# Query/key rows stored in six slots and loaded over 48 partitions at once, with the gate loads issued by ScalarE and the maximum rows by two engines

### What does this kernel compute?

```python
def _L0_attn_ref(x, Wqkv, bqkv, Wo, bo):
    H = 16; hd = D // H
    qkv = (x @ Wqkv.T + bqkv).reshape(B, H, S, 3 * hd)
    q, k, v = jnp.split(qkv, 3, axis=-1)
    scores = jnp.einsum('bhsd,bhtd->bhst', q, k) * (1.0 / math.sqrt(hd))
    attn = jax.nn.softmax(scores, axis=-1)
    vals = jnp.einsum('bhst,bhtd->bhsd', attn, v).reshape(B, S, D)
    return vals @ Wo.T + bo

def _L0_ffn_ref(u, centroids, expert_biases, Wr, br, Ws, bs):   # 16 experts, 2 chosen per token
    s = jax.nn.softmax(u @ centroids.T + expert_biases, axis=-1)
    topk_vals, topk_idx = jax.lax.top_k(s, 2)
    g_topk = jnp.sum(jax.nn.one_hot(topk_idx, N_r) * topk_vals[..., None], axis=-2)
    xe = jnp.einsum('bsd,eod->bseo', u, Wr) + br
    routed = jnp.einsum('bse,bseo->bso', g_topk, xe)
    shared = (jnp.einsum('bsd,eod->bso', u, Ws) + jnp.sum(bs, axis=0)) / N_s
    return u + routed + shared

xn = _layernorm(x)
x = x + _L0_attn_ref(xn, ...) * _silu(_L0_ffn_ref(xn, ...))
# then layer 1: a convolution, a state-space scan, a top-1 expert network
```

### Which lines change?

A store now writes all six slots of its kind, in three DMAs instead of one that writes three slots; the scratch in DRAM has six slots per kind. A load takes all 48 partitions in one DMA, where there were three. `WT` is 4 instead of 1: the rows for the fixed operands keep the order of a whole sequence, so that kinds 0 and 3 are also one DMA with 1 KB pieces, where there were twelve with 256 B pieces, and the fixed operand is read from them with a stride of 16 elements instead of 4. GpSimd's reordering copies change their strides in the same way. The gate store and all gate loads are issued by ScalarE instead of SyncE, the first three loads of a window at slots 55, 57 and 61 instead of 52, 54 and 57. Of the four small DMAs of maximum rows per tile, SyncE issues the first two at its slot, and ScalarE the other two.

```diff
--- before.py
+++ after.py
@@ -32,7 +32,7 @@
 RING = 2
 RTL = 4
 RTX = RTL * P
-WT = 1
+WT = 4
 WX = WT * P
 WIN = 64
 UNITS = TILES * NU
@@ -238,7 +238,7 @@
 
 
         gate_dram = nc.dram_tensor("gate_scratch", (2, NE0, S), F32).ap()
-        qk_dram = nc.dram_tensor("qk_scratch", (2, 4, 3, P, S), BF16).ap()
+        qk_dram = nc.dram_tensor("qk_scratch", (2, 4, NROW // HD, P, S), BF16).ap()
         k_dram = nc.dram_tensor("k_scratch", (INNER, KPAD), F32).ap()
         ea_dram = nc.dram_tensor("ea_scratch", (INNER, NST), F32).ap()
         xs_dram = nc.dram_tensor("xs_scratch", (2 * TOKENS, D + 1), F32).ap()
@@ -477,33 +477,23 @@
 
             def store_rows(K, kind):
                 sp.wait_ge(split_step, 14 * K + (4, 11, 7, 14)[kind])
-                sp.dma_start(qk_dram[K % 2, kind].rearrange("n p s -> p n s"),
-                             (parts, parts2)[kind // 2][:, kind % 2, :, :]).then_inc(rows_stored[kind], 16)
+                of = (parts, parts2)[kind // 2][:, kind % 2]
+                for at, a, b in (((0, 0, 3), (3, 0, 2), (5, 0, 1)), ((0, 0, 3), (3, 1, 3), (5, 2, 3)))[kind % 2]:
+                    sp.dma_start(qk_dram[K % 2, kind, at:at + b - a].rearrange("n p s -> p n s"),
+                                 of[:, a:b, :]).then_inc(rows_stored[kind], 16)
 
             def load_rows(n, kind):
                 if n >= RING:
                     sp.wait_ge(ex_psum, NU * RTL * (n - RING + 1))
-                sp.wait_ge(rows_stored[kind], 16 * (n + 1))
-                m, base = (QT, KT)[kind % 2], HALF * (kind // 2)
-                for at, a, b in (((0, 0, 3), (3, 0, 2), (5, 0, 1)), ((0, 0, 3), (3, 1, 3), (5, 2, 3)))[kind % 2]:
-                    r0, r1 = base + HD * at, base + HD * (at + b - a)
-                    of = qk_dram[n % 2, kind, a:b].rearrange("n (d j) s -> (n d) j s", d=HD)
-                    if kind in (0, 3):
-                        for w in range(RTL // WT):
-                            sp.dma_start(woven(m, r0, r1, n, w), of[:, :, WX * w:WX * w + WX]).then_inc(rows_loaded[kind][n % RING], 16)
-                    else:
-                        sp.dma_start(ring(m, r0, r1, n), of).then_inc(rows_loaded[kind][n % RING], 16)
-
-            def gates_in(K, i):
-                n = 8 * K + i
-                if n >= 3:
-                    eo = 2 * ((n - 3) % 8) + 1
-                    sp.wait_ge(ff_psum, NX * ((n - 3) // 8) + eo + 2)
-                if i == 0:
-                    sp.wait_ge(gate_stored, 16 * K + 16)
-                sp.dma_start(xg[n % 3][:, :, :],
-                             gate_dram[K % 2, 2 * i:2 * i + 2, :].rearrange("e s -> (e s)").partition_broadcast(P))\
-                    .then_inc(gate_loaded[n % 3], 16)
+                sp.wait_ge(rows_stored[kind], 3 * 16 * (n + 1))
+                m, r0 = (QT, KT)[kind % 2], HALF * (kind // 2)
+                of = qk_dram[n % 2, kind].rearrange("n (d j) s -> (n d) j s", d=HD)
+                if kind in (0, 3):
+                    for w in range(RTL // WT):
+                        sp.dma_start(woven(m, r0, r0 + NROW, n, w), of[:, :, WX * w:WX * w + WX])\
+                            .then_inc(rows_loaded[kind][n % RING], 16)
+                else:
+                    sp.dma_start(ring(m, r0, r0 + NROW, n), of).then_inc(rows_loaded[kind][n % RING], 16)
 
             def zero_rows(n):
                 if n == 0:
@@ -514,20 +504,20 @@
 
             for G in SLOTS:
                 k, l = divmod(G, WIN)
+                t = TPB * k + l // NU - 1
+                if l % NU == 4 and 0 <= t < TILES:
+                    sp.wait_ge(ms_emptied, filled("nm", t))
+                    for h in (0, 1):
+                        x0 = P * (t % RTL) + BLK * h
+                        sp.dma_start(ring(QT, NMROW, AROW, t // RTL)[:, :, x0:x0 + BLK],
+                                     nmT[12 * h:12 * h + 12, :]).then_inc(nm_rows, 16)
                 if 0 <= k + 1 < B:
                     for kind, stored, loaded in ((0, 29, 33), (2, 35, 38), (1, 41, 43), (3, 46, 49)):
                         if l == stored:
                             store_rows(k + 1, kind)
                         if l == loaded:
                             load_rows(k + 1, kind)
-                    if l == 49:
-                        sp.wait_ge(ms_emptied, filled("gT", k + 1))
-                        sp.dma_start(gate_dram[(k + 1) % 2], gT[(k + 1) % 2][0:NE0, :]).then_inc(gate_stored, 16)
-                    if l in (52, 54, 57):
-                        gates_in(k + 1, (52, 54, 57).index(l))
                 if 0 <= k < B:
-                    if l in (10, 18, 22, 30, 35):
-                        gates_in(k, 3 + (10, 18, 22, 30, 35).index(l))
                     if l in (13, 61):
                         zero_rows(2 * k + l // 61)
             sp.wait_ge(ms_emptied, filled("back", B - 1))
@@ -670,7 +660,7 @@
                 if step == 0:
                     pool.wait_ge(ms_emptied, filled(("q", "k")[side], K))
                     if K:
-                        pool.wait_ge(rows_stored[side], 16 * K)
+                        pool.wait_ge(rows_stored[side], 3 * 16 * K)
                     pool.tensor_copy(h, f[:, :]).then_inc(split_step, 1)
                 elif step == 1:
                     pool.wait_ge(split_step, n)
@@ -685,7 +675,7 @@
             def reorder(K, side, part):
                 pool.wait_ge(split_step, 14 * K + 7 * side + 4)
                 if K and part == 0:
-                    pool.wait_ge(rows_stored[2 + side], 16 * K)
+                    pool.wait_ge(rows_stored[2 + side], 3 * 16 * K)
                 to_form, of_form = ((BY_HEAD, BY_TOKEN), (BY_TOKEN, BY_HEAD))[side]
                 pool.tensor_copy(parts2[:, side, part, :].rearrange(to_form, q=TPB // WT, s=BLK),
                                  parts[:, side, part, :].rearrange(of_form, q=TPB // WT, s=BLK)).then_inc(split_step, 1)
@@ -896,7 +886,7 @@
             def rows_in(t, kinds):
                 n = t // RTL
                 for kind in kinds:
-                    parts_in = 3 * RTL // WT if kind in (0, 3) else 3
+                    parts_in = RTL // WT if kind in (0, 3) else 1
                     pe.wait_ge(rows_loaded[kind][n % RING], parts_in * 16 * (n // RING + 1))
 
             def max_unit(n):
@@ -1294,6 +1284,17 @@
                 act.wait_ge(ms_filled, filled(what, n))
                 act.copy(to, of).then_inc(ms_emptied, 1)
 
+            def gates_in(K, i):
+                n = 8 * K + i
+                if n >= 3:
+                    eo = 2 * ((n - 3) % 8) + 1
+                    act.wait_ge(ff_psum, NX * ((n - 3) // 8) + eo + 2)
+                if i == 0:
+                    act.wait_ge(gate_stored, 16 * K + 16)
+                act.dma_start(xg[n % 3][:, :, :],
+                             gate_dram[K % 2, 2 * i:2 * i + 2, :].rearrange("e s -> (e s)").partition_broadcast(P))\
+                    .then_inc(gate_loaded[n % 3], 16)
+
             for G in SLOTS:
                 k, l = divmod(G, WIN)
                 now, nxt, was = 0 <= k < B, 0 <= k + 1 < B, 0 <= k - 1 < B
@@ -1308,9 +1309,9 @@
                 if l % NU == 3 and 0 <= t < TILES:
                     wait(act, nm_rows, NH * 16 * t)
                     emptied("nm", t, nmT[:, :], MSb[0:3 * NU, 0:P])
-                if 4 <= l % NU < 4 + NH and 0 <= t < TILES:
-                    h = l % NU - 4
-                    if h == 0:
+                if l % NU in (4, 5) and 0 <= t < TILES:
+                    h = l % NU - 2
+                    if h == 2:
                         act.wait_ge(ms_emptied, filled("nm", t))
                     x0 = P * (t % RTL) + BLK * h
                     act.dma_start(ring(QT, NMROW, AROW, t // RTL)[:, :, x0:x0 + BLK],
@@ -1346,6 +1347,13 @@
                     if k >= 1:
                         act.wait_ge(gate_stored, 16 * k)
                     emptied("gT", k + 1, gT[(k + 1) % 2][0:NE0 + 2, :], MS[0:NE0 + 2, :])
+                if nxt and l == 49:
+                    act.wait_ge(ms_emptied, filled("gT", k + 1))
+                    act.dma_start(gate_dram[(k + 1) % 2], gT[(k + 1) % 2][0:NE0, :]).then_inc(gate_stored, 16)
+                if nxt and l in (55, 57, 61):
+                    gates_in(k + 1, (55, 57, 61).index(l))
+                if now and l in (10, 18, 22, 30, 35):
+                    gates_in(k, 3 + (10, 18, 22, 30, 35).index(l))
                 if 0 <= k + 2 < B and l in (56, 57, 58, 60):
                     normalize(k + 2, (56, 57, 58, 60).index(l))
                 if now and l == 59:
```

### What does the profiler show before the change?

The page is one execution under the profiler, slowest core; times in us unless marked ns, Lnnn a source line. Parts: engine busy times, 40 slices in busy tenths (PEclk is TensorE's granted clock), DMA queues, the critical chain, the costliest instruction groups (busy, mean ns, idle before and its releaser), DMA issues.

```text
span 1185.0 us, 18500 instructions
## 1 busy us (share of the span) xinstructions
PE 834.3 (70%) x6570; PEld 403.2 (34%) x6570; DVE 681.2 (57%) x1263; ACT 553.7 (47%) x1067; POOL 500.7 (42%) x621
## 2 busy tenths in 40 slices
PE   0119859679678688598597698867548654989891
PEld 0003213223123133133132132156335433767781
DVE  5516636556546557557366476055889954344337
ACT  1202626456446445456364365433336643656552
POOL 1606626437247138057255251028437675111232
PEclk9999969889889789899699698557778987899996
DMA  6452733643634545436536420010000068669432
GB/s 179 85 112 103 136 107 107 122 118 112 112 111 128 94 125 122 105 100 144 117 98 128 113 94 1 1 10 1 0 1 0 0 178 233 192 201 273 125 89 71
DMA packets 163118, 122.88 MB, mean 104 GB/s; under 512 B 73673, under 2 KB 149346, under 8 KB 162146
## 3 DMA queue, kind: packets, MB, share of 16 engines
q1 hardware_dynamic: 154466, 117.29, 39.2%
q0 software_dynamic: 2048, 4.21, 1.0%
q10 hardware_dynamic: 6528, 0.39, 0.4%
HBM read 97.79 MB, written 23.69 MB: 103 GB/s over the span
## 4 chain that ended last, share of the span: by engine, by line
PE 33%; DMA 20%; DVE 14%; POOL 11%; issue 9%; SPq 8%; ACT 4%; ACTq 1%; DVEq 0%; POOLq 0%
SPq L493 7%; DMA qk_scratch<-parts 6%; PE AV L943 6%; PE MX L908 5%; DMA QT<-nmT 5%; PE FF L933 5%; DMA Tt<-k_scratch 4%; POOL xg L720 3%; DMA xg<-gate_scratch 3%; POOL xs_scratch L855 3%; DVE U L1825 2%; DVE nmax L1592 2%; PE MX L1192 2%; DMA gate_scratch<-gT 2%; PE MX L1091 1%
## 5 line engine op out<-in xcount | busy, mean ns | idle before, releaser
L1592 DVE TENSOR_REDUCE nmax<-MX 128x1 f32<-128x512 f32 x512 | 335.3, 684 | 287.3 <-PE MX L908 285.9
L1306 ACT ACTIVATE E<-EX 128x512 f32<-128x512 f32 x512 | 295.9, 597 | 291.7 <-PE EX L919 270.1
L908 PE MATMUL MX<-KT,QT 48*128 48x512 bf16 x512 | 191.4, 422 | 74.8 <-DVE nmax L1592 33.7
L919 PE MATMUL EX<-QT,KT 51*128 51x512 bf16 x512 | 195.6, 432 | 54.0 <-DMA QT<-nmT 49.6
L720 POOL TENSOR_TENSOR xg<-xg,xnT 128x512 f32<-128x512 f32 x128 | 161.4, 1270 | 94.6 <-DMA xg<-gate_scratch 94.6
L933 PE MATMUL FF<-xg,w_r 64*128 64x512 f32 x256 | 139.9, 627 | 46.8 <-POOL xg L720 46.1
L943 PE MATMUL AV<-E,vp 128*32 128x512 f32 x1024 | 159.3, 698 | 0.7 <-ACT E L1306 0.7
L934 PE MATMUL MA<-xg,w_r 64*128 64x512 f32 x256 | 140.5, 629 | 0.0
L908 PEld LDWEIGHTS MX<-KT,QT 48*128 48x128 bf16 x512 | 48.9, 115 | 241.0 <-DVE nmax L1592 152.1
L743 POOL TENSOR_TENSOR vals<-OT,rden 128x128 f32<-128x128 f32 x32 | 13.0, 407 | 232.8 <-DVE rden L1600 232.8
L1091 PE MATMUL MX<-w_cv,hR 128*128 128x256 f32 x192 | 56.3, 437 | 39.8 <-DVE vgb L1821 39.8
(11 more groups left out here) (285 smaller groups left out, 1425.9 us busy)
## 6 DMA issues: line engine op xcount, KB each, us to landing
xg<-gate_scratch SPq DMA_DIRECT2D x64, 512.0 KB, 4.2
Tt<-k_scratch SPq DMA_DIRECT2D x16, 1024.0 KB
qk_scratch<-parts SPq DMA_DIRECT2D x32, 384.0 KB, 6.2
eab<-ea_scratch SPq DMA_DIRECT2D x16, 512.0 KB, 5.3
QT<-qk_scratch SPq DMA_DIRECT2D x32, 96.0 KB
QT<-qk_scratch SPq DMA_DIRECT2D x8, 384.0 KB
KT<-qk_scratch SPq DMA_DIRECT2D x8, 384.0 KB
KT<-qk_scratch SPq DMA_DIRECT2D x32, 96.0 KB
```

Of the source, the lines that this page charges most:

```text
L908: pe.matmul(MX[n % 2][:, :], fixed(QT, 0, NROW, t, h, c), moving(KT, 0, NROW, t, h), start=True, stop=True).then_inc(mx_psum, 1)
L919: pe.matmul(EX[n % 2][:, :], fixed(KT, HALF, AROW, t, h, c), moving(QT, HALF, AROW, t, h), start=True, stop=True).then_inc(ex_psum, 1)
L1306: act.activation(E[:, a % 2, h, :], EX[n % 2][:, :], ACT.Exp, scale=float(HD) ** -0.5).then_inc(e_ready, 1)
L1592: dve.tensor_reduce(nmax[t % 2][:, :, :].rearrange("p h c -> p (h c)")[:, u:u + 1], MX[G % 2][:, :], AX.X, ALU.max, negate=True).then_inc( ...
```

### How long did it take before?

| | before |
|---|---|
| measured time, median of 3 runs | 1186.58 us (1182.9 to 1188.55) |
| the profiled execution | 1187.15 us |
| its span in the profile | 1185.0 us |
| mean granted TensorE clock | 0.863 |
| TensorE matmuls busy | 834.3 us (70%) |
| VectorE busy | 681.2 us (57%) |
| ScalarE busy | 553.7 us (47%) |
| GpSimd busy | 500.7 us (42%) |
| SyncE's DMA queue | 154466 packets, 117.29 MB, 39.2% of the 16 DMA engines' span |
| ScalarE's DMA queue | 6528 packets, 0.39 MB, 0.4% |

### What was expected?

The prediction took the attention stage to be bound by a chain through SyncE's issue stream. From 1186.6 us it took 45 (gates), 20 (maximum rows) and 5 (filling), added 6 (costs): about 1122 us, range 1070 to 1182.

### Did it help?

Run time went up by 1.9%.

The changed kernel takes 1208.04 us, the median of 4 runs (1206.24 to 1209.57), against 1185.08 us (1182.9 to 1188.55) for the kernel before, beside which it was timed. The ratio is 1.019, with a 95% interval of 1.0159 to 1.0222: the change makes the kernel about 23 us slower. The profiled execution has a span of 1205.3 us and a mean granted clock of 0.846.

A forecast was written before the change was run, and what follows sets the result against it.

The forecast's parts named there:

- The maximum rows, forecast as 20 us gained: TensorE's wait for maximum rows, 50 us in all: 20 us taken off, as shorter loads free the DMA engines.
- The first half: In the maximum-rows term: shorter loads free the shared DMA engines, the reason given for the 20 us.
- The second half: In the maximum-rows term: half of these rows now stand in SyncE's program behind waits for stores; no separate size given.
- The case of about 1205 us: Maximum rows of slots 36 and 52 behind 10 us stores: two 5 us waits per window, eight windows; slower kernel 0.13.
- a kernel at 1122 us: The whole kernel's predicted time after all gains and costs, from 1186.6 us.
- The gates, forecast as 45 us gained: Experts' wait for scaled inputs, 46 to 57 us: 45 off, as gates no longer stand behind SyncE's loads.
- The rows, forecast as little on their own: Query/key row stores and loads: one load per kind, 3072 packets become 768, each store grows by 384 packets.
- about 15 us of issue time saved per window: SyncE's issue stream: one load per kind with 1 KB pieces cuts issue time by about 15 us per window.
- 5 us before the first window: The filling stretch before the first window: some 5 us more gained.
- The costs, forecast as 6 us: Eight gate issues of about 0.5 us and waits on ScalarE per window, wider-stride weight reads, lower clock: 6 us.
- 25 of the 70 us: Forecast gains outside the gates: 20 us on the maximum rows and 5 us in the filling stretch.

The follow-up runs named there:

- rows part alone: Kernel before with six slots stored, 48 partitions loaded at once and WT = 4, gates on SyncE and all maximum rows on ScalarE: 1117.95 us, ratio 0.9422.

### Why the forecast of a faster kernel was wrong

**The outcome and its main cause.** The kernel became 23 us slower (1185.1 to 1208.0 us) because SyncE issues half of each tile's maximum rows in program order behind its waits for stores. In the changed kernel's trace the rows of slot 52 are ready at 399.2 us and issued by SyncE at 404.1, right behind the load of kind 3, which had waited for its store to land. They land 9.4 us later, with TensorE idle for 10.5 us. TensorE's wait for maximum rows grew from 49.6 to 109.6 us, 80.3 us of it in seven such stalls, one in each window that loads rows for a next one. With all of these rows issued by ScalarE and nothing else undone, the kernel took 1137.4 us. With SyncE still issuing its half, but that one load moved behind the rows in its program, it took 1134.6 us. The half on SyncE alone, put into the kernel before, took 1230.9 us against 1187.9.

**The maximum rows, forecast as 20 us gained.** This is the step that failed. It counted the shorter loads, which free the DMA engines, and put no price on the waits in SyncE's program. The first half held: with the changed stores and loads alone the wait for maximum rows fell from 49.6 to 15.8 us. The second half, priced at nothing, cost 71 us on top of the rest of the change. The forecast did name that case as its way to the other side, at about 1205 us, but gave a slower kernel a chance of 0.13. The row needed to price it was at hand. Before the change, a load issued by SyncE started 10.7 us after its store; a small transfer that stands behind such a load in the same program waits for whatever is left of that. In the changed kernel the rows are ready 4.3 us after the issue of the store (394.9 us) and wait the remaining 4.9 us. In both traces TensorE reaches the use of these rows 4.6 us after they are ready (396.5 after 391.9 us before the change, 403.8 after 399.2 us behind it), so no more than 4.6 us of issue and transfer together can hide.

**The case of about 1205 us.** That it lies near the measured 1208 us is in part luck. It took two places per window, slots 36 and 52, at some 5 us each, and started from a kernel at 1122 us. Only slot 52 costs: the stalls at slot 36 (29.3 us in all) are as long with all of these rows on ScalarE (29.2 us). And the kernel without the half on SyncE stands at 1137 us, not at 1122.

**The gates, forecast as 45 us gained.** The mechanism was right and the size was not. With only the gates moved to ScalarE the experts' wait fell from 46.1 to 1.4 us, but the kernel gained 15 us (1188.0 to 1172.6), as the wait for maximum rows grew from 49.6 to 89.3 us. Both waits end near the last stores and loads of a window, so they are no sum: when one goes, the other is reached sooner. With the changed stores and loads in place the gates on ScalarE even cost 19 us (1118.0 with the gates on SyncE, 1137.4 with them on ScalarE). The wait for maximum rows is 44.2 us there instead of 15.8, and the experts' wait 2.6 us instead of 26.6, so these two nearly cancel; the matmuls are also busy for 9 us more (836.8 us instead of 827.8), at a mean granted clock of 0.879 instead of 0.893. Most of the longer wait is at slot 36, 29 us instead of 12, where ScalarE issues a gate load of 512 KB right ahead of the rows. Whether that load or the other times of the gates hold them back was not isolated, and the cause of the 19 us stays open.

**The rows, forecast as little on their own.** The forecast counted about 15 us of issue time saved per window, then credited it only through the gates, the maximum rows and 5 us before the first window. The rows part alone saves about 13 us of issue, as a store in three DMAs takes 1.6 to 2.2 us to issue where one DMA took 0.4. The 5 us came: in the changed kernel the first matmul that waits for rows starts at 68.1 us instead of 73.5. The changed stores and loads alone, `WT` = 4 included, took the kernel from 1188.0 to 1118.0 us, 70 us. With `WT` = 1 kept, that is with four loads of 256 B pieces instead of one of 1 KB pieces for two of the four kinds, it took 1135.6 us. So about 52 us come from storing six slots and loading 48 partitions at once, and about 18 us from `WT` = 4; the longer pieces and the fewer loads were not told apart.

**The costs, forecast as 6 us.** The forecast named the slower weight loads, but not GpSimd's slower copies. Neither was timed alone. GpSimd's copies take 1.81 us instead of 1.00, and the rows' weight loads 145 ns instead of 115, where the step between elements is 32 bytes instead of 8; with the old order they are back at 1.00 us and 114 ns. The Trainium skill, in SBUF — State Buffer, section Door 1: The DMA port swizzle, says that memory lines are 16 bytes and that an access which crosses to a new line pays a penalty. The two traces agree in direction, with +81% on the copies and +26% on the weight loads. The changed order still won, as the kernel with the old one was 18 us slower. The clock went the other way than the forecast had it. From 100 to 600 us the mean granted clock, as a share of full speed, was 0.88 before the change, with TensorE's matmuls busy for 394 us; 0.84 in the changed kernel, with 372 us; and 0.95 with the rows part alone, with 431 us. The fuller TensorE had the higher clock here.

**How the parts add up.** From 1188.0 us: rows -70 to 1118.0, gates +19 to 1137.4, half of the maximum rows on SyncE +71 to 1208.0. The last figure was timed beside 1185.1 us for the kernel before and the others beside 1188.0, so some 3 us of the sum are uncertain. Of these three the forecast found 25 of the 70 us, had the gates with the wrong sign in this order, and left the last out.

**Two causes of one wait.** A late small transfer has two parts. In one window of the kernel before with the half added, the rows wait 16.4 us to be issued and land in 1.86 us. In one window of the changed kernel they wait 4.9 us and land in 9.4 us, behind the load just issued. The Trainium skill, in DMA: Bandwidth & Descriptors, section Issuing engines are not separate DMA queues, says that transfers issued by any engine run on the same 16 DMA engines and interleave. This case agrees: before the change all of these rows were issued by ScalarE, and in one window they still took 9.9 us while SyncE's loads and a store were in flight. A queue of their own did not protect them.

### What carries over to other kernels?

Before a small urgent transfer is given to an engine that also moves bulk data, write down what stands ahead of it in that engine's program at that slot, above all waits for transfers to land; what is left of such a wait is paid once it and the transfer are longer than the slack until the use (4.6 us here). If it must go there, put it ahead of the blocking wait: one load moved by four slots was worth 73 us here. Two waits that end on the same stretch are not added in a forecast, and of a change in three parts each part is best timed by itself: this one held 70 us of gain under 90 us of loss. A part can also change sign with what is around it: the gates on ScalarE gained 15 us in the kernel before and cost 19 us behind the changed stores and loads.

### What did the runs show of the hardware?

- The time that a DMA of 32 KB or less takes depends on what is in flight. The gate store (median of eight) landed in 2.2 us when it followed twelve loads whose issue took 8.6 us (in the trace before, such a store is issued at 413.5 us and the DMA engines are idle from about 415), and in 7.7 us right behind one load of 768 KB. The maximum rows, 3 KB each, landed in 1.86 us in one place and in 9.39 us in another.
- Issue cost goes with the number of DMAs more than with their bytes. One load of 768 KB was issued in 0.32 us, while four that move the same bytes in 256 B pieces took 2.8 us and twelve took 8.6 us.
- Twice the bytes did not always make a store slower. From the issue of a store to the load that waits for it, stores of 384 KB in one DMA took 2.8 to 3.0 us (kinds 0 and 2) and 9.5 to 11.3 us (kinds 1 and 3, each stored right behind a load of three DMAs). With 768 KB in three DMAs, where only the rows part was changed, kinds 0 and 2 took 3.8 to 4.2 and 7.1 to 7.9 us, but kinds 1 and 3 took 8.4 to 10.0. The loads ahead of them were changed too, so no run shows which of the two did it.
